# One change to a graph-network kernel on one core: half-size hot matrices in the walk, zero products ahead of a wait in the dense stage, 192 columns of a GAT head moved between engines

## The chip, the cores and the metric

The kernel runs on one core of one Trainium2 chip. The metric is the device time in microseconds (us), the median of three runs. A separate execution was taken by the hardware profiler; its times are the ones that rows below show. Engines are called PE (TensorE; PEld is its weight loading), DVE (VectorE), ACT (ScalarE), POOL (GpSimd) and SP (SyncE). L1204 is line 1204 of the kernel.

## The reference, cut to what matters

The inputs are a node matrix `x` (3125 x 96, float32) and 100,000 edges `src`, `dst`. Two graph layers stand between layer norms:

```python
# L0: attention over edges, 4 heads of 24 columns
scores = clip(einsum('ehd,ehd->eh', (x @ qW)[src], (x @ kW)[dst]), -10, 10)
w      = exp(scores) / (segment_sum(exp(scores), src)[src] + 1e-8)
res    = x + segment_sum(w[:, :, None] * (x @ vW)[dst], src)
x      = layernorm(x + res)
# L1: three GAT layers
h   = x @ W[l];  e = leaky_relu(alpha_s[src] + alpha_d[dst], 0.2)
x_l = relu(segment_sum(softmax over dst of e * h[src], dst) + b[l])
x   = layernorm(x + x_3)
```

The kernel never walks the edges one by one. It counts how many edges join each pair of nodes, and then treats both layers as dense sums over 3200 x 3200 node pairs (25 x 25 cells of 128 x 128), each pair weighted with its count.

## The kernel before

The program is written engine by engine; each engine has its own instruction list, and semaphores (`s_...`) order them. Nothing is scheduled by a planner: the order is that of the code. Four parts follow one another.

**Sort** (to about 310 us): the edges are sorted on DVE, with transposes on PE. The change does not touch it.

**Walk** (310 to 658 us): 1024 steps, in `WBLOCKS` = 64 blocks of `WB` = 16 steps. For each block DVE builds four one-hot ("hot") matrices per step, in bf16, with one comparison `is_equal` (L1204, 8192 columns): `hot` has two buffers of 16 steps each. PE multiplies them (L677): step `t` takes the matrices of its own step and of the step two back (`back`), so the first pair of steps of a block still reads the other buffer. Steps go to two running sums in turn (`x = t % 2`), in four PSUM banks. ACT copies each sum to `held` (L922, L924), and SP writes `held` to DRAM (`snaps`), one transfer of 512 KB per half of a block. DVE waits before each block until PE has finished the first step of each sum in the block before:

```python
for x in range(2):
    dve.wait_ge(s_step[x], SNAP * blk + SNAP + 1)   # s_step starts at 2 * SNAP = 16
```

**Dense stage** (about 660 to 1318 us): 125 steps, `NFC` = 5 chunks of `NB` = 25 row blocks. In a step DVE takes differences of snapshots as edge counts (`cnt`, L1230 to L1233), PE makes the scores of four heads (L685, `scores`), ACT takes exponentials (L931, L933, L935), DVE clips and multiplies with the counts (L1239, L1242, L1244), and PE adds the weighted values (L713, `sums`). POOL sends each `cnt` to DRAM by a transfer of its own queue (L532) and waits for it to land before the next one; SP loads the snapshots of later steps. PE's order in a chunk is scores of step n+1, then sums of step n, and the sums wait for DVE's L1244 of step n (semaphore `s_w`). At a chunk's end ACT copies the sums out (L942) after the last one, and PE clears the banks (L721).

**GAT layers** (three times, with a loop of 50 steps each, `GAT_STEPS`; 25 steps are 13 cells = 1664 columns wide, 25 are 12 cells = 1536 wide). In step n:

- PE turns the counts into columns (L821, `turn`, two steps ahead), and later adds `chosen` of four heads (L836), after DVE's and POOL's parts of step n.
- DVE makes heads 0, 1 and 2: `chosen = max(u_row, knee) * counts`, one instruction for each head (L1410, counts from PSUM).
- Head 3 (`SIDE`) goes another way: ACT copies the counts to SBUF (L1034, `c_side`), makes `max(u, knee)` as Relu with bias `-knee` (L1038) and Identity with bias `knee` (L1041), and POOL multiplies with `c_side` (L559).
- `chosen` has eight slots, four for each of two steps in turn. So ACT's L1038 and DVE's L1410 of step n wait until PE has added step n-2 (`s_head`).

## Time and profile before

| | |
|---|---|
| three runs | 2458.16, 2459.25, 2460.01 us; median 2459.25 |
| profiled execution, own time | 2459.26 us |
| its span from first to last instruction | 2457.6 us |
| DVE busy | 1986.0 us, 81% |
| PE busy | 1635.5 us, 67% |
| ACT busy | 1573.3 us, 64% |
| POOL busy | 619.9 us, 25% |
| chain that ended last | DVE 50%, PE 25%, issue 15%, ACT 8% |

The share of an engine is a mean over four parts with different limits, so the table says only that DVE is the engine that is busy longest, and the chain of work that ended last says that half of the time is DVE's and a quarter PE's. What a change in one part is worth has to be read from that part.

### The profile page before, as it was taken

The page shows a single profiled execution, that of the slowest core. Times are in us where ns is not written, and L with a number is a line of the kernel's source. Part 1 is how long each engine was busy: PE and PEld are TensorE (multiplying, and loading weights), DVE is VectorE, ACT ScalarE, POOL GpSimd, SP SyncE. Part 2 cuts the span into 40 slices and gives each one's busy share as a digit, 9 for nine tenths or more (in the row PEclk, how much of TensorE's full clock was granted, in tenths as well). Part 3 has the DMA queues.
Part 4 walks back from the last instruction along what each step waited for, and adds up shares of the span by engine and source line. Part 5 has one row for each costly group of instructions (what it writes and reads, how often), then busy time and mean ns, then how long its engine had stood idle before and what let it go on. Part 6 is the DMA issues. An engine that isn't in the chain of part 4 may idle for free.

```text
span 2457.6 us, 44678 instructions
## 1 busy us (share of the span) xinstructions
PE 1635.5 (67%) x15780; PEld 931.7 (38%) x15780; DVE 1986.0 (81%) x1592; ACT 1573.3 (64%) x2163; POOL 619.9 (25%) x297
## 2 busy tenths in 40 slices
PE   2432566767588888888884656665666665676663
PEld 2322266666544444444442422333422333332232
DVE  9787588888688888888887199996299995399996
ACT  1110056666667777777774588885588884688883
POOL 1000000000012121111110046563066562056651
PEclk7655799999978887878786789999799998799998
DMA  1000035444465555555551022220022220122220
GB/s 36 0 0 0 0 155 202 189 196 196 168 113 97 96 98 93 98 92 97 96 97 19 22 71 77 72 78 21 22 84 77 72 78 9 42 74 76 76 72 20
DMA packets 220491, 195.55 MB, mean 80 GB/s; under 512 B 103494, under 2 KB 184518, under 8 KB 220352
## 3 DMA queue, kind: packets, MB, share of 16 engines
q1 hardware_dynamic: 138352, 173.13, 22.0%
q0 software_dynamic: 82000, 20.49, 8.7%
q8 instruction: 98, 1.61, 0.3%
q14 instruction: 41, 0.34, 0.0%
HBM read 104.69 MB, written 88.85 MB: 79 GB/s over the span
## 4 chain that ended last, share of the span: by engine, by line
DVE 50%; PE 25%; issue 15%; ACT 8%; SPq 1%; DVEq 1%; DMA 0%; ACTq 0%; POOL 0%; POOLq 0%
DVE chosen L1410 23%; DVE hot L1204 11%; PE acc L685 7%; PE acc L713 6%; DVE key L1117 4%; DVE wts L1244 3%; DVE key L1118 3%; ACT wts L935 3%; ACT wts L933 3%; PE acc L773 2%; PE acc L677 2%; PE acc L605 2%; PE acc L836 1%; PE acc L764 1%; PE acc L614 1%
## 5 line engine op out<-in xcount | busy, mean ns | idle before, releaser
L1410 DVE SCALAR_TENSOR_TENSOR chosen<-u_row,knee,acc 128x1664 f32<-128x1664 f32 (+1 forms) x450 | 807.1, 1872 | 17.3 <-ACT c_side L1034 15.4
L559 POOL TENSOR_TENSOR chosen<-chosen,c_side 128x1664 f32<-128x1664 f32 (+1 forms) x150 | 486.4, 3243 | 442.0 <-ACT chosen L1041 442.0
L836 PE MATMUL acc<-chosen,v_sb 128*32 128x384 f32 (+1 forms) x4800 | 444.6, 512 | 13.4 <-DVE chosen L1410 12.2
L532 POOL DMA_DIRECT2D counts<-cnt x125 | 122.4, 979 | 1179.4 <-DVE cnt L1233 975.6
L685 PE MATMUL acc<-qk_all 32*128 32x512 f32 x2000 | 344.6, 562 | 10.3 <-ACT wts L931 2.9
L1204 DVE TENSOR_TENSOR hot<-stair,vals 128x8192 bf16<-128x8192 bf16 x64 | 283.2, 4425 | 61.8 <-PE acc L677 61.2
L821 PE MATMUL acc<-ident,c 128*128 128x128 bf16 x1875 | 137.4, 227 | 279.1 <-DVE chosen L1410 249.8
L677 PE MATMUL acc<-hot 128*128 128x128 bf16 x4096 | 241.7, 220 | 106.4 <-DVE hot L1204 106.4
L1038 ACT ACTIVATE chosen<-u_row,neg_knee 128x1664 f32<-128x1664 f32 (+1 forms) x150 | 244.4, 1629 | 97.5 <-PE acc L836 97.5
L685 PEld LDWEIGHTS acc<-qk_all 32*128 32x128 f32 x2000 | 203.4, 227 | 222.7 <-issue 152.1
L713 PE MATMUL acc<-wts,v_sb 128*32 128x320 f32 x2000 | 222.6, 577 | 84.9 <-DVE wts L1244 84.9
L677 PEld LDWEIGHTS acc<-hot 128*128 128x128 bf16 x4096 | 231.1, 98 | 117.1 <-issue 117.1
L821 PEld LDWEIGHTS acc<-ident,c 128*128 128x128 bf16 x1875 | 111.4, 101 | 383.5 <-DVE chosen L1410 351.6
L931 ACT ACTIVATE wts<-acc 128x1280 f32<-128x1280 f32 x125 | 154.6, 1237 | 156.3 <-PE acc L685 152.9
L1041 ACT ACTIVATE chosen<-chosen,knee 128x1664 f32<-128x1664 f32 (+1 forms) x150 | 244.4, 1630 | 4.9
L922 ACT COPY held<-acc 128x128 f32<-128x128 f32 x512 | 135.9, 265 | 162.8 <-PE acc L677 162.1
L1034 ACT COPY c_side<-acc 128x1664 bf16<-128x1664 bf16 (+1 forms) x150 | 221.0, 1473 | 16.5 <-PE acc L821 16.5
L836 PEld LDWEIGHTS acc<-chosen,v_sb 128*32 128x32 f32 x4800 | 143.1, 111 | 226.6 <-issue 193.7
L1242 DVE TENSOR_TENSOR wts<-wts,cnt 128x1280 f32<-128x1280 f32 x125 | 186.5, 1492 | 14.9
L1244 DVE SCALAR_TENSOR_TENSOR wts<-wts,cnt 128x1280 f32<-128x1280 f32 x125 | 186.0, 1488 | 9.9 <-ACT wts L935 9.7
L935 ACT ACTIVATE wts<-wts,minus 128x1280 f32<-128x1280 f32 x125 | 170.3, 1362 | 4.1
L933 ACT ACTIVATE wts<-acc,plus 128x1280 f32<-128x1280 f32 x125 | 165.3, 1322 | 0.0
(193 smaller groups left out, 1411.3 us busy)
## 6 DMA issues: line engine op xcount, KB each, us to landing
snaps<-held SPq DMA_DIRECT2D x128, 512.0 KB, 3.2
r_in<-snaps SPq DMA_DIRECT2D x626, 64.0 KB, 2.1
c<-counts SPq DMA_DIRECT2D x75, 416.0 KB, 3.2
c<-counts SPq DMA_DIRECT2D x75, 384.0 KB, 3.1
counts<-cnt POOLq DMA_DIRECT2D x125, 160.0 KB, 3.6
out_dram<-chosen SPq DMA_DIRECT2D x1, 1152.0 KB
edge<-in_src_dram SPq DMA_DIRECT2D x1, 390.6 KB
edge<-in_dst_dram SPq DMA_DIRECT2D x1, 390.6 KB
```

Source lines behind the costliest of these rows:

```text
L559: nc.gpsimd.tensor_tensor(out_w, out_w, c_side[:, n % 2, 0:w], ALU.mult).then_inc(s_pooled, 1)
L677: last = nc.tensor.matmul(acc[:, x + t // 2 % 2 * 2, 0:P], hot[:, kk, 2 * h, tt, :], hot[:, kk, 2 * h + 1, tt, :], start=False, stop=False ...
L685: return nc.tensor.matmul(psU[h // 2][:, to:to + w], qk_all[rows, 1, b * P:(b + 1) * P], qk_all[rows, 0, c * FC + at:c * FC + at + w], sta ...
L713: last = nc.tensor.matmul(psV[HS * h:HS * h + HS, half, :], v_sb[:, b, HS * h:HS * h + HS], wts[:, b % RING, h // 2, at:at + FC // 2], sta ...
L821: last = nc.tensor.transpose(psC[n % 2][:, k * P:(k + 1) * P], c16[:, n % GR, k * P:(k + 1) * P], ident16[:])
L836: last = nc.tensor.matmul(acc[HS * h:HS * h + HS, q, 0:w], h_sb[:, b, HS * h:HS * h + HS], chosen[:, (n * HEADS + h) % WS, q * w:(q + 1) * w],
L935: nc.scalar.activation(wts[:, j, 1, :], wts[:, j, 1, :], ACT.Exp, bias=minus10[:]).then_inc(s_exp, 1)
L1038: nc.scalar.activation(out_w, u_row[:, SIDE, GFROM[c] * P:GFROM[c] * P + w], ACT.Relu, bias=neg_knee[:, b:b + 1]).then_inc(s_lift, 1)
L1041: nc.scalar.activation(out_w, out_w, ACT.Identity, bias=knee[:, b, SIDE:SIDE + 1]).then_inc(s_lifted, 1)
L1204: nc.vector.tensor_tensor(hot[:, k].rearrange("p r t (j two) -> p (r t) j two", two=2), stair[:].rearrange("p (j two) -> p j two", two=2). ...
L1244: nc.vector.scalar_tensor_tensor(both(wts[:, j, 1, :]), both(wts[:, j, 1, :]), E_HI, times, ALU.min, ALU.mult).then_inc(s_w, 1)
L1410: nc.vector.scalar_tensor_tensor(chosen[:, (n * HEADS + h) % WS, 0:w], u_row[:, h, GFROM[c] * P:GFROM[c] * P + w], knee[:, b, h:h + 1], ps ...
```

## The change

Three edits, one in each of the last three parts.

1. Walk: `hot` has four buffers of 8 steps instead of two of 16. DVE fills one buffer with an instruction of half the size, and waits ahead of each until PE has done the first step of each sum three buffers back. PE waits for a buffer twice in a block.
2. Dense stage: between the scores of step n+1 and the sums of step n, PE issues `IDLE` = 3 products of a zero matrix (128 x 128) with 192 zero columns in float32. They add zero to columns 320 to 511 of the PSUM bank of the first half of the sums, which nothing reads. The clearing of the two banks at the start of a chunk is 512 columns wide instead of 320.
3. GAT loops: the last `EXTRA` = 192 columns of head 2 leave DVE's third instruction. ACT makes them with a narrow Relu and a narrow Identity, POOL multiplies them with `c_side` in an instruction of its own. POOL starts both products after ACT's last Identity.

```diff
-            vals = sb("vals", [P, WBLOCKS, 4, WB, 2], BF16, span)
+            vals = sb("vals", [P, 2 * WBLOCKS, 4, SNAP, 2], BF16, span)
-                hot = sb("hot", [P, 2, 4, WB, P], BF16, part)
+                hot = sb("hot", [P, 4, 4, SNAP, P], BF16, part)
...
+    IDLE = 3
+    EXTRA = 192
+        zero32 = zero16[:].bitcast(F32)
...
                         pool.wait_ge(s_lifted, f * len(GAT_STEPS) + n + 1)
                         out_w = chosen[:, (n * HEADS + SIDE) % WS, 0:w]
-                        nc.gpsimd.tensor_tensor(out_w, out_w, c_side[:, n % 2, 0:w], ALU.mult).then_inc(s_pooled, 1)
+                        nc.gpsimd.tensor_tensor(out_w, out_w, c_side[:, n % 2, 0:w], ALU.mult)
+                        out_v = chosen[:, (n * HEADS + SIDE - 1) % WS, w - EXTRA:w]
+                        nc.gpsimd.tensor_tensor(out_v, out_v, c_side[:, n % 2, w - EXTRA:w], ALU.mult).then_inc(s_pooled, 1)
...
-                    pe.wait_ge(s_hot, blk + 1)
                     for t in range(WB):
+                        if t % SNAP == 0:
+                            pe.wait_ge(s_hot, 2 * blk + t // SNAP + 1)
                         x = t % 2
-                        back = (k, t - 2) if t >= 2 else (1 - k, t - 2 + WB)
+                        at = 2 * k + t // SNAP
+                        back = (at, t % SNAP - 2) if t % SNAP >= 2 else ((at - 1) % 4, t % SNAP - 2 + SNAP)
...
-                    nc.tensor.matmul(psV[:, half, :], zero16[:, 0:P], zero16[:, 0:FC // 2], start=True, stop=False,
-                                     skip_group_check=True)
+                    nc.tensor.matmul(acc[:, 6 + half, :], zero16[:, 0:P], zero16[:], start=True, stop=False, skip_group_check=True)
                 for b in range(NB):
                     if not (last and b == NB - 1):
                         scores(c + (b + 1) // NB, (b + 1) % NB)
+
+                    for _ in range(IDLE):
+                        nc.tensor.matmul(acc[:, 6, FC // 2:], zero32[:, 0:P], zero32[:, 0:512 - FC // 2], start=False, stop=False,
+                                         skip_group_check=True)
                     sums(c, b)
...
-                        nc.scalar.activation(out_w, u_row[:, SIDE, GFROM[c] * P:GFROM[c] * P + w], ACT.Relu,
-                                             bias=neg_knee[:, b:b + 1]).then_inc(s_lift, 1)
-                        act.wait_ge(s_lift, m + 1)
-                        nc.scalar.activation(out_w, out_w, ACT.Identity, bias=knee[:, b, SIDE:SIDE + 1]).then_inc(s_lifted, 1)
+                        out_v = chosen[:, (n * HEADS + SIDE - 1) % WS, w - EXTRA:w]
+                        end = GFROM[c] * P + w
+                        nc.scalar.activation(out_w, u_row[:, SIDE, GFROM[c] * P:end], ACT.Relu, bias=neg_knee[:, 1, b:b + 1]).then_inc(s_lift, 1)
+                        nc.scalar.activation(out_v, u_row[:, SIDE - 1, end - EXTRA:end], ACT.Relu, bias=neg_knee[:, 0, b:b + 1]).then_inc(s_lift, 1)
+                        act.wait_ge(s_lift, 2 * m + 1)
+                        nc.scalar.activation(out_w, out_w, ACT.Identity, bias=knee[:, b, SIDE:SIDE + 1])
+                        act.wait_ge(s_lift, 2 * m + 2)
+                        nc.scalar.activation(out_v, out_v, ACT.Identity, bias=knee[:, b, SIDE - 1:SIDE]).then_inc(s_lifted, 1)
...
                     blk = i * 2 + k
-                    for x in range(2):
-
-                        dve.wait_ge(s_step[x], SNAP * blk + SNAP + 1)
-                    nc.vector.tensor_tensor(hot[:, k].rearrange("p r t (j two) -> p (r t) j two", two=2),
...
+                    for half in range(2):
+                        for x in range(2):
+
+                            dve.wait_ge(s_step[x], SNAP * blk + SNAP // 2 * (half + 1) + 1)
+                        nc.vector.tensor_tensor(hot[:, 2 * k + half].rearrange("p r t (j two) -> p (r t) j two", two=2),
...
                         for h in range(SIDE):
-                            nc.vector.scalar_tensor_tensor(chosen[:, (n * HEADS + h) % WS, 0:w],
-                                                           u_row[:, h, GFROM[c] * P:GFROM[c] * P + w], knee[:, b, h:h + 1],
-                                                           psC[n % 2][:, 0:w], ALU.max, ALU.mult).then_inc(s_chosen, 1)
+                            v = w if h < SIDE - 1 else w - EXTRA
+                            nc.vector.scalar_tensor_tensor(chosen[:, (n * HEADS + h) % WS, 0:v],
+                                                           u_row[:, h, GFROM[c] * P:GFROM[c] * P + v], knee[:, b, h:h + 1],
+                                                           psC[n % 2][:, 0:v], ALU.max, ALU.mult).then_inc(s_chosen, 1)
```

The line numbers of the changed kernel differ from those of the kernel before (L1221 there is L1204 here, for example); the rows below carry each program's own. First place, DVE in the walk's loop, before: two comparisons of 16 steps in a pass of the loop, each behind waits for PE's two step counters.

```order
L1196 MEMSET hot 128x4x128 [waits s_chain]
L1198 UNCONDITIONAL_BRANCH [waits s_chain]
L1198 ISA
L1204 ISA [waits s_step1,s_step0]
L1204 TENSOR_TENSOR hot<-stair,vals 128x8192
L1203 ISA
```

And of the change:

```order
L1212 MEMSET hot 128x4x128 [waits s_chain]
L1214 UNCONDITIONAL_BRANCH [waits s_chain]
L1214 ISA
L1221 ISA [waits s_step1,s_step0]
L1221 TENSOR_TENSOR hot<-stair,vals 128x4096
L1220 REGISTER_ALU
```

The instruction is half as wide, the waits ahead of each are of the same kind, and a pass of the loop holds four of them instead of two. Second place, PE at the start of a dense chunk, before: the clearing, the scores of the next step, the sums of this one.

```order
L721 MATMUL acc<-zero 128x320 x2
L685 MATMUL acc<-qk_all 128x512 x2
L685 MATMUL acc<-qk_all 128x128
L685 MATMUL acc<-qk_all 128x512 x2
L685 MATMUL acc<-qk_all 128x128 x3
L713 MATMUL acc<-wts,v_sb 32x320 x8
```

And of the change:

```order
L730 MATMUL acc<-zero 128x512 x2
L694 MATMUL acc<-qk_all 128x512 x2
L694 MATMUL acc<-qk_all 128x128
L694 MATMUL acc<-qk_all 128x512 x2
L694 MATMUL acc<-qk_all 128x128 x3
L736 MATMUL acc<-zero 128x192 x3
L722 MATMUL acc<-wts,v_sb 32x320 x8
```

Three zero products now stand between scores and sums, ahead of the place where PE waits. Third place, ACT at the start of a GAT loop, before (`gain` and `knee` are made once ahead of the loop):

```order
L1017 ACTIVATE gain<-neg_as 128x100 [waits s_sc]
L1018 ACTIVATE knee<-neg_as 128x100
L1034 COPY c_side<-acc 128x1664 [waits s_pooled,s_ct]
L1038 ACTIVATE chosen<-u_row,neg_knee 128x1664 [waits s_head]
L1041 ACTIVATE chosen<-chosen,knee 128x1664 [waits s_lift]
```

And of the change:

```order
L1046 COPY c_side<-acc 128x1664 [waits s_pooled,s_ct]
L1052 ACTIVATE chosen<-u_row,neg_knee 128x1664 [waits s_head]
L1053 ACTIVATE chosen<-u_row,neg_knee 128x192
L1054 ISA
L1055 ACTIVATE chosen<-chosen,knee 128x1664 [waits s_lift]
L1056 REGISTER_ALU
L1057 ACTIVATE chosen<-chosen,knee 128x192 [waits s_lift]
```

Each wide activation is followed by a narrow one; the narrow Relu stands between the wide Relu and the wide Identity that waits for it, and POOL's start waits for the last narrow Identity.

## Rows read from the trace of the kernel before

**Rows 1.** Stretches: us, PE, PEld, DVE, ACT, POOL busy (x), clock share, DMA share, GB/s.

```profile
310.10:658.50 348.40, 241.93 (x4099) 231.06 (x4096) 285.77 (x65) 232.30 (x1024) 0.00 (x0) 0.99 0.48 190
674.40:1318.10 643.70, 554.89 (x3976) 263.30 (x3976) 555.77 (x522) 472.05 (x373) 121.17 (x124) 0.81 0.57 95
815.30:828.80 13.50, 10.19 (x103) 5.45 (x100) 13.10 (x13) 11.47 (x10) 2.12 (x3) 1.00 0.47 83
1186.40:1203.40 17.00, 15.57 (x86) 7.39 (x82) 11.08 (x11) 11.14 (x10) 2.60 (x3) 0.50 0.45 75
```

**Rows 2.** Timeline of the walk: start, us, engine, line [idle before <-releaser].

```profile
402.20 4.42 DVE L1204 TENSOR_TENSOR hot<-stair,vals 128x8192 bf16<-128x8192 bf16 x1 [0.96 <-PE acc L677]
...
406.75 3.75 PE L677 MATMUL acc<-hot 128*128 128x128 bf16 x64 [1.65 <-DVE hot L1204]
...
407.59 4.42 DVE L1204 TENSOR_TENSOR hot<-stair,vals 128x8192 bf16<-128x8192 bf16 x1 [0.96 <-PE acc L677]
```

**Rows 3.** Dense stage, DVE's last instruction of two successive steps.

```profile
819.83 1.48 DVE L1244 SCALAR_TENSOR_TENSOR wts<-wts,cnt 128x1280 f32<-128x1280 f32 x1
...
824.32 1.49 DVE L1244 SCALAR_TENSOR_TENSOR wts<-wts,cnt 128x1280 f32<-128x1280 f32 x1
```

**Rows 4.** Dense stage, PE's scores and sums of the same steps.

```profile
822.58 1.96 PE L685 MATMUL acc<-qk_all 32*128 32x512 f32 x16
825.86 1.28 PE L713 MATMUL acc<-wts,v_sb 128*32 128x320 f32 x16 [1.32 <-DVE wts L1244]
```

**Rows 5.** Dense stage, PE's sums and scores in the stretch from 1186 us.

```profile
1194.81 2.36 PE L713 MATMUL acc<-wts,v_sb 128*32 128x320 f32 x16
1197.10 3.42 PE L685 MATMUL acc<-qk_all 32*128 32x512 f32 x16
```

**Rows 6.** Dense stage, DVE at the start of a chunk.

```profile
1190.30 0.83 DVE L1239 TENSOR_SCALAR wts<-wts 128x1280 f32<-128x1280 f32 x1 [3.43 <-ACT wts L931]
```

**Rows 7.** Dense stage, POOL's transfers: first and last of eight successive issues.

```profile
818.27 0.87 POOL L532 DMA_DIRECT2D counts<-cnt  x1 [5.72 <-DVE cnt L1233]
...
851.77 0.87 POOL L532 DMA_DIRECT2D counts<-cnt  x1 [3.78 <-issue]
```

**Rows 8.** GAT layers by line and shape: xcount | busy us, mean ns | idle before.

```profile
L1410 DVE SCALAR_TENSOR_TENSOR chosen<-u_row,knee,acc 128x1664 f32<-128x1664 f32 x225 | 418.6, 1939 | 11.9 <-ACT c_side L1034 10.4 <-PE acc L836 1.4
L1410 DVE SCALAR_TENSOR_TENSOR chosen<-u_row,knee,acc 128x1536 f32<-128x1536 f32 x225 | 388.8, 1805 | 5.4 <-ACT c_side L1034 4.9 <-PE acc L836 0.4
L559 POOL TENSOR_TENSOR chosen<-chosen,c_side 128x1664 f32<-128x1664 f32 x75 | 252.4, 3365 | 281.9 <-ACT chosen L1041 281.9
L559 POOL TENSOR_TENSOR chosen<-chosen,c_side 128x1536 f32<-128x1536 f32 x75 | 234.0, 3120 | 160.1 <-ACT chosen L1041 160.1
...
L1041 ACT ACTIVATE chosen<-chosen,knee 128x1664 f32<-128x1664 f32 x75 | 126.2, 1683 | 2.4
...
L1041 ACT ACTIVATE chosen<-chosen,knee 128x1536 f32<-128x1536 f32 x75 | 118.2, 1576 | 2.4
```

**Rows 9.** Timeline of one GAT step, 1664 columns.

```profile
1488.97 1.68 ACT L1038 ACTIVATE chosen<-u_row,neg_knee 128x1664 f32<-128x1664 f32 x1 [0.75 <-PE acc L836]
...
1490.68 1.68 ACT L1041 ACTIVATE chosen<-chosen,knee 128x1664 f32<-128x1664 f32 x1
...
1492.27 1.53 ACT L1034 COPY c_side<-acc 128x1664 bf16<-128x1664 bf16 x1
1492.51 3.36 POOL L559 TENSOR_TENSOR chosen<-chosen,c_side 128x1664 f32<-128x1664 f32 x1 [2.21 <-ACT chosen L1041]
...
1497.05 3.00 PE L836 MATMUL acc<-chosen,v_sb 128*32 128x416 f32 x32
...
1500.12 1.68 ACT L1038 ACTIVATE chosen<-u_row,neg_knee 128x1664 f32<-128x1664 f32 x1 [0.75 <-PE acc L836]
```

**Rows 10.** DVE by line in 1423.5 to 1427.0 us, ahead of POOL's first product.

```profile
L1410 DVE SCALAR_TENSOR_TENSOR chosen<-u_row,knee,acc 128x1664 f32<-128x1664 f32 x2 | 3.8, 1945 | 3.5 <-ACT c_side L1034 3.5
```

More of the change, by code:

```diff
@@ L203, in build @@
             gain = sb("gain", [P, NB, HEADS], F32, span)
-            neg_knee = sb("neg_knee", [P, NB], F32, span)
+            neg_knee = sb("neg_knee", [P, 2, NB], F32, span)
             c16 = sb("c16", [P, GR, GCMAX], BF16, span)
@@ L668, in _ @@
                     blk = i * 2 + k
-                    pe.wait_ge(s_hot, blk + 1)
                     for t in range(WB):
+                        if t % SNAP == 0:
+                            pe.wait_ge(s_hot, 2 * blk + t // SNAP + 1)
                         x = t % 2
-                        back = (k, t - 2) if t >= 2 else (1 - k, t - 2 + WB)
+                        at = 2 * k + t // SNAP
+                        back = (at, t % SNAP - 2) if t % SNAP >= 2 else ((at - 1) % 4, t % SNAP - 2 + SNAP)
                         pe.wait_ge(s_snap[x], SNAP * blk + t // 2 + 1)
-                        for kk, tt in (back, (k, t)):
+                        for kk, tt in (back, (at, t % SNAP)):
                             for h in range(2):
@@ L1189, in twice @@
             def twice(ap):
-                return ap.rearrange("p (b t) -> p b t", t=WB).unsqueeze(3).to_broadcast([P, WBLOCKS, WB, 2])
+                return ap.rearrange("p (b t) -> p b t", t=SNAP).unsqueeze(3).to_broadcast([P, 2 * WBLOCKS, SNAP, 2])
             for h in range(2):
@@ L1194, in _ @@
                 link(nc.vector.tensor_copy(by_step[:, 1, h], twice(got[:, h, :])))
-            link(nc.vector.memset(hot[:, 1, :, WB - 2:WB, :], 0.0))
+            link(nc.vector.memset(hot[:, 3, :, SNAP - 2:SNAP, :], 0.0))
             dve.sem_inc(s_prep, 1)
@@ L1200, in _ @@
                     blk = i * 2 + k
-                    for x in range(2):
-                        dve.wait_ge(s_step[x], SNAP * blk + SNAP + 1)
-                    nc.vector.tensor_tensor(hot[:, k].rearrange("p r t (j two) -> p (r t) j two", two=2),
-                                            stair[:].rearrange("p (j two) -> p j two", two=2).unsqueeze(1)
-                                            .to_broadcast([P, 4 * WB, P // 2, 2]),
-                                            vals[:, bass.ds(blk, 1)].rearrange("p b r t two -> p (b r t) two").unsqueeze(2)
-                                            .to_broadcast([P, 4 * WB, P // 2, 2]), ALU.is_equal).then_inc(s_hot, 1)
+                    for half in range(2):
+                        for x in range(2):
+                            dve.wait_ge(s_step[x], SNAP * blk + SNAP // 2 * (half + 1) + 1)
+                        nc.vector.tensor_tensor(hot[:, 2 * k + half].rearrange("p r t (j two) -> p (r t) j two", two=2),
+                                                stair[:].rearrange("p (j two) -> p j two", two=2).unsqueeze(1)
+                                                .to_broadcast([P, 4 * SNAP, P // 2, 2]),
+                                                vals[:, bass.ds(2 * blk + half, 1)].rearrange("p b r t two -> p (b r t) two").unsqueeze(2)
+                                                .to_broadcast([P, 4 * SNAP, P // 2, 2]), ALU.is_equal).then_inc(s_hot, 1)
             dve.wait_ge(s_pe, len(G4))
@@ L1396, in _ @@
                     dve.wait_ge(s_sce, 2 * f + 2)
-                    nc.vector.tensor_scalar(neg_knee[:], one(knee[:].rearrange("p b h -> p h b")[:, SIDE:SIDE + 1, :]), -1.0, None, ALU.mult
+                    nc.vector.tensor_scalar(neg_knee[:], knee[:].rearrange("p b h -> p h b")[:, SIDE - 1:SIDE + 1, :], -1.0, None, ALU.mult
                                             ).then_inc(s_sc, 1)
```

## The prediction, as it was put on record

> **What bounds the kernel now.** I read the page's table of engines first, then the stretches [rows 1], then the timeline of each part that is edited. DVE is busy 81% of the span, but what makes the time differs in the three parts.
>
> In the walk a block takes 5.39 us from one comparison to the next [rows 2]: 4.42 us for the comparison, 0.96 us in which DVE stands idle and PE has to begin the block. DVE waits for PE's first two steps, and those wait for the comparison's end. So the two engines pass the work to and fro, and neither is full: over the walk DVE is busy 286 of 348 us, PE 242, ACT 232 [rows 1].
>
> In the dense stage 125 steps take about 644 us [rows 1], 5.15 us each. While PE's granted clock is 1.00 (2.4 GHz), a step takes 4.49 us [rows 3], and DVE is busy 13.1 of 13.5 us [rows 1]: it sets the pace, and PE stands idle 1.32 us ahead of each sums [rows 4]. But the granted clock of the stage is 0.81 [rows 1]: PE is put down to 1.2 GHz again and again. There the sums take 2.36 us instead of 1.28 and the scores 3.42 instead of 1.96 [rows 4, 5], 5.8 us together, over DVE's 4.49. In the stretch at 0.50 [rows 1] PE is busy 15.6 of 17 us and DVE 11.1.
>
> In the GAT loops DVE is full: 225 instructions of 1664 columns with 11.9 us of idle time in all [rows 8]. ACT stands idle 0.75 us in a step, waiting for PE, and POOL 2.21 us [rows 9].
>
> **The walk's edit.** Each half comparison waits for a first pair of steps three buffers back, where PE was long ago, so DVE's 0.96 us should go. What is late next? PE, ACT and DRAM writes: in a walk of 285 us PE would be 85% busy, ACT 82%, and the DMA share would rise from 0.48 to 0.59 [rows 1]. None is full.
>
> The price of the half comparison is not in the trace. Below, with no fixed part, it is 4.42 / 2 = 2.21 us. The nearest DVE row with two widths is L1410: 1939 and 1805 ns for 128 columns' difference, 1.05 ns a column, so about 0.20 us is fixed [rows 8]; with that, half is (4.42 + 0.20) / 2 = 2.31. I take 2.29. Successive DVE instructions start 0.08 us before the one ahead ends (three of 1.94 us in a step of 5.575 us, half of the 11.15 us between the two L1038 in rows 9 that are two steps apart) [rows 8, 9]. So a half starts every 2.21 us, a block every 4.42, and 64 blocks save 64 x (5.39 - 4.42) = 62 us. PE's piece after the last comparison is half of 3.75 us [rows 2], which saves 1.9; a slower clock at the first pieces gives about 1 back. **Walk: -63.** Bounds: -72 (no fixed part) and -33, if each of the 128 waits costs a hand-over like the one from DVE to PE, 0.13 us (406.75 less the end at 406.62) [rows 2], with no overlap: 2.44 us a half.
>
> **The dense stage's edit.** Three float32 products of 192 columns. In the sums eight products of 320 columns, four side by side, take 1.28 us at clock 1.00, in four passes (x16 is eight products in two instructions each) [rows 4]: 0.32 us a pass, so 192 columns 0.19, and 3 x 2 = 6 passes 1.15 us. The trace has no product of this shape between these two; below, without the drain at the end, passes start 0.27 us apart and six cost 0.97. Both fit in the 1.32 us of idle time ahead of the sums, so at 2.4 GHz the products delay nothing. At 1.2 GHz six cost 2.36 / 4 x 0.6 x 6 = 2.1 us, and PE's step becomes 2.36 + 3.42 + 2.1 = 7.9 us [rows 5]: that is what it costs when the cover is gone.
>
> What would they bring? With them PE works about 4.4 of 4.49 us. Ahead of a fall of the clock the engine had stood idle in every step, as rows 4 show; in the walk, with PE at work 3.75 of 5.39 us, it was granted 0.99 [rows 1, 2]. How much the chip wants these rows don't say; I take it that PE without idle time keeps 2.4 GHz. Then 120 ordinary steps take 4.50 us = 540. Four chunk borders stay, since they are a chain and no lack of clock: DVE waits 3.43 us there [rows 6], which makes 7.9 us of a step; with sums at 1.28 us about 7.5, together 30. The last step's tail is 4 us. At the stage's start and after each border PE will still begin at 1.2 GHz: one step of 7.9 us or a part of it, 2.5 us lost at each of five places = 12. Sum 586 against 644: **dense -58.** Bounds: -70 with nothing lost at the borders; on the other side POOL. Its chain (issue, landing, issue) is not held up by DVE between 818.27 and 851.77 and needs 33.5 us for seven steps, 4.79 each [rows 7]. If that were its pace at 4.50, DVE would run out of free `cnt` buffers, and 120 steps cost 35 us more. Two of those seven landings were late; without them the chain has 4.5 us, so I count POOL as just hidden.
>
> **The GAT edit.** DVE loses 192 columns of one instruction: 192 x 1.05 ns = 0.20 us, so its step falls from 5.575 to 5.375 us, for 150 steps 30 us in all. ACT gets two narrow activations. L1041 with 1683 and 1576 ns gives 0.84 ns a column and 0.29 us fixed [rows 8], so each lasts 0.45 us; the next starts 0.09 before the end (1490.68 + 1.68 against 1492.27 [rows 9]), so each costs 0.36. The narrow Relu also fills the 0.12 us that ACT now loses between Relu and Identity (1.71 us apart, against 1.59 to the copy [rows 9]). ACT's work rises from 4.83 (5.575 - 0.75) to about 5.4 us, as long as DVE's step.
>
> The time is not set by either. A slot of `chosen` goes round: ACT's Relu and Identity, POOL, PE's sums, then ACT again, two steps on. Now: 1488.97 to 1492.36 on ACT (3.39), 0.15 to POOL, 3.36 there, 0.07 to PE, 3.00, and 0.07 to the next Relu [rows 9] (both 0.07 are the gap from 1500.05 to 1500.12) = 10.04 us for two steps, hidden under 11.15. After: ACT's last Identity ends 1.59 + 0.36 + 1.59 + 0.45 = 3.99 us after the first Relu's start, 0.60 later. POOL starts only then and has a second product: 3365 and 3120 ns give 1.91 ns a column and 0.18 us fixed, so 0.55 us; I count 0.45 for some overlap. The ring is 10.04 + 0.60 + 0.45 = 11.09 us, 5.54 a step, over DVE's 5.375. The gain on the wide steps is 0.03 x 75 = 2.6 us. On 1536 columns the ring is 0.69 us shorter (0.107 twice on ACT, 0.245 on POOL, 3.00 x 32/416 = 0.23 on PE), 10.40 or 5.20 a step, against 5.175 now (three times 1805 less 0.08): a loss of 1.9 us. **GAT: 0.** Bounds: -30, with the narrow instructions nearly free (0.16 us, no fixed part: the ring falls under DVE's step), and +27, with none overlapped and the fixed part paid in full (ring 11.46 and 10.77).
>
> One rule speaks against this edit by another way: the Trainium skill (Perfetto Trace Analysis, section Optimizing Scalar/DVE Operations) says that GpSimd and VectorE share an SBUF read port, so that moving work between those two might not help. The trace does not agree for this instruction: L1410 took 1945 ns ahead of POOL's first product [rows 10] and 1939 over the layers [rows 8], with POOL at work more than half of the time. By the rule the term would be about +52 (the port rival below), by the rows 0.
>
> **Sum.** The profiled execution's own time, 2459.26 us (span 2457.6), is that of the median, 2459.25. 2459 - 63 - 58 + 0 = **2338 us**.
>
> **The rivals.**
> - *The ring in GAT does not bind.* If narrow instructions cost half of what I count, DVE sets the step: -30. 2308 us. For it: small DVE and ACT instructions overlap; against: ACT, too, would be as full as DVE.
> - *POOL's transfers set the dense step* at 4.79: +35, 2373 us. For it: the eight issues in rows 7; against: two late landings make it.
> - *The products don't lift the clock.* If the level still alternates in the shares of 0.81 (62% at 2.4 GHz, 38% at 1.2), steps take 1 / (0.62 / 4.5 + 0.38 / 7.9) = 5.4 us against 5.15: +31 in the stage, 2427 us. For it: the scores keep PE at work too, and the clock fell.
> - *The walk keeps a wait*, 2.44 us a half: -33 instead of -63, 2368 us.
> - *Port.* DVE stops while POOL's second product reads: 0.55 x 150 = 82 us on DVE, 52 over the forecast, 2390 us. Rows 10 speak against it.
> - *Slower than before.* The clock stays at 1.2 GHz through the stage, since PE at 7.9 us a step is its own brake: 120 x 3.4 = 408 over the forecast, 2746 us. It decides from where a step takes 5.15 + 63 / 125 = 5.65 us, about half of the stage at 1.2 GHz. Against it: today it climbs back out of every such stretch, with less work on PE.
>
> **How the numbers follow.** Forecast 0.48, with its own range of 2321 to 2355; GAT's ring not binding 0.15; POOL 0.14; clock not lifted 0.10; walk's wait 0.07; port 0.03; slower 0.03. A range of 2306 to 2378 holds the first three and the walk's wait, 0.84 less what lies at its edges, about 0.8. No change within 0.2%, about what a measurement of this kernel can tell, needs two of the misses together: 0.01. Slower 0.03, faster 0.96.
>
> **What would show it.** Walk: comparisons of 2.2 to 2.3 us that start 2.21 apart, no idle time by PE, span about 285. Dense: clock 0.95 or more, steps 4.50, the products 1.0 to 1.15 us, PE's wait ahead of the sums still there but short; POOL's DMA waits tell that rival. GAT: wide steps of about 5.54, PE's sums released by POOL instead of DVE, DVE idle 0.17 us a step with PE as releaser. The prediction is wrong if the dense clock stays near 0.81, or if a GAT step takes 5.38.

## The result, and the profile after

The changed kernel took 2398.87 us (median of four runs, 2396.94 to 2401.95) beside 2459.29 before (2458.16 to 2460.01): a ratio of 0.9756, 95% interval 0.9739 to 0.9773. So it is faster by 60 us, where 121 were forecast, and lies 21 us above the range. By part, from the traces (spans 2457.6 and 2397.8 us):

| part | before, us | after, us | difference | forecast |
|---|---|---|---|---|
| walk, first comparison to PE's end | 348.3 | 284.0 | -64.3 | -63 |
| dense stage, first L1244 / L1261 to the last one's start | 639.9 | 578.7 | -61.2 | -58 |
| three GAT loops, first L1410 / L1428 to the last one's end | 814.0 | 875.3 | +61.3 | 0 |
| what lies before, between and after them | | | +4.4 | |

Two terms came within 4 us of what was worked out. The third is the miss. The view of stretches of the changed kernel: walk, dense stage, then the three GAT loops (us, busy time of PE, PEld, DVE, ACT, POOL with counts, share of the full clock granted, DMA share, GB/s; [rows 1] before):

```profile
310.75:594.79 284.04, 252.12 (x4098) 231.16 (x4096) 284.04 (x129) 235.49 (x1023) 0.00 (x0) 0.99 0.59 233
610.71:1193.40 582.69, 551.31 (x4720) 315.27 (x4720) 546.41 (x522) 472.98 (x374) 108.10 (x124) 0.98 0.63 105
1296.64:1585.81 289.17, 200.27 (x2159) 84.14 (x2163) 261.44 (x150) 258.50 (x250) 184.99 (x99) 0.91 0.22 67
1674.76:1967.91 293.15, 204.27 (x2159) 85.46 (x2163) 261.44 (x150) 258.47 (x250) 184.89 (x99) 0.90 0.22 66
2057.23:2350.23 293.00, 204.00 (x2159) 85.42 (x2163) 261.44 (x150) 258.43 (x250) 184.92 (x99) 0.90 0.22 66
```

The same view of the first GAT loop of the kernel before:

```profile
1423.60:1694.48 270.88, 183.39 (x2167) 80.67 (x2167) 269.02 (x150) 231.33 (x150) 162.15 (x50) 0.98 0.24 72
```

In the walk DVE is busy for the whole of its 284 us. In the dense stage the clock is 0.98 instead of 0.81. In a GAT loop DVE has 7.6 us less to do, as the edit meant it, but the loop takes 18 to 22 us more, PE is busy 17 to 21 us longer with the same products, and its clock is 0.90 instead of 0.98.

The walk by line and shape of the changed kernel (count | busy us, mean ns | idle time before; [rows 2] before):

```profile
L1221 DVE TENSOR_TENSOR hot<-stair,vals 128x4096 bf16<-128x4096 bf16 x128 | 282.0, 2291 | 0.5 <-DVE hot L1212 0.5
```

A half comparison lasts 2.291 us, and DVE does not wait. The dense stage, timeline of one step (start, us, engine, line [idle time before it]; [rows 3, 4] before):

```profile
824.44 1.49 DVE L1261 SCALAR_TENSOR_TENSOR wts<-wts,cnt 128x1280 f32<-128x1280 f32 x1
...
827.19 1.96 PE L694 MATMUL acc<-qk_all 32*128 32x512 f32 x16
...
828.93 1.49 DVE L1261 SCALAR_TENSOR_TENSOR wts<-wts,cnt 128x1280 f32<-128x1280 f32 x1
829.08 1.24 PE L736 MATMUL acc<-zero 128*128 128x192 f32 x6
...
830.47 1.28 PE L722 MATMUL acc<-wts,v_sb 128*32 128x320 f32 x16
```

The step is 4.49 us, the three products take 1.24 us and fill most of the place of the 1.32 us of idle time. At a chunk border DVE waits 2.58 us instead of 3.43 ([rows 6] before):

```profile
727.26 0.83 DVE L1256 TENSOR_SCALAR wts<-wts 128x1280 f32<-128x1280 f32 x1 [2.58 <-ACT wts L943]
```

The GAT layers by line and shape ([rows 8] before):

```profile
L1428 DVE SCALAR_TENSOR_TENSOR chosen<-u_row,knee,acc 128x1664 f32<-128x1664 f32 x150 | 285.2, 1943 | 46.2 <-PE acc L848 35.8 <-ACT c_side L1046 10.4
...
L1428 DVE SCALAR_TENSOR_TENSOR chosen<-u_row,knee,acc 128x1472 f32<-128x1472 f32 x75 | 130.6, 1741 | 0.0
...
L566 POOL TENSOR_TENSOR chosen<-chosen,c_side 128x192 f32<-128x192 f32 x150 | 82.5, 550 | 0.0
...
L1057 ACT ACTIVATE chosen<-chosen,knee 128x192 f32<-128x192 f32 x150 | 66.0, 440 | 0.0
...
L848 PE MATMUL acc<-chosen,v_sb 128*32 128x416 f32 x2400 | 257.3, 576 | 86.2 <-POOL chosen L566 86.2
```

The prices of the instructions are those forecast: 0.55 us on POOL, 0.44 on ACT, 0.20 us less on DVE (1943 - 1741 ns). PE's sums now wait for POOL, as forecast. What was not forecast is that the sums themselves are longer: 576 ns of one product in the mean, 524 before. The timeline of four steps of the second loop shows where:

```profile
1700.93 3.00 PE L848 MATMUL acc<-chosen,v_sb 128*32 128x416 f32 x32 [1.43 <-POOL chosen L566]
...
1704.30 0.90 PE L833 MATMUL acc<-ident,c 128*128 128x128 bf16 x13 [0.37 <-DVE chosen L1428]
...
1706.72 4.70 PE L848 MATMUL acc<-chosen,v_sb 128*32 128x416 f32 x32 [1.53 <-POOL chosen L566]
...
1711.35 0.90 PE L833 MATMUL acc<-ident,c 128*128 128x128 bf16 x13
...
1711.49 1.68 ACT L1052 ACTIVATE chosen<-u_row,neg_knee 128x1664 f32<-128x1664 f32 x1 [2.11 <-PE acc L848]
1711.56 9.18 DVE L1428 SCALAR_TENSOR_TENSOR chosen<-u_row,knee,acc 128x1664 f32<-128x1664 f32 x5 [1.94 <-PE acc L848]
1712.18 3.00 PE L848 MATMUL acc<-chosen,v_sb 128*32 128x416 f32 x32
...
1717.08 0.90 PE L833 MATMUL acc<-ident,c 128*128 128x128 bf16 x13 [1.90 <-DVE chosen L1428]
```

At 1706.72 the sums take 4.70 us, since most of them run at 1.2 GHz. ACT then waits 2.11 us and DVE 1.94 us for them, and the step takes 7.4 us instead of 5.7. PE does the next sums at once and then stands idle 1.90 us, until DVE, which was held up, has caught up. In this loop every fourth step of 1664 columns is such a step.

### The profile page after: what moved, and what is told of

Its sections match the earlier page's. It is cut to its first block, busy times and chain, and to the rows that moved or that the text cites. A ratio compares the mean times of both kernels' runs of the same rounds, so it can differ in the third digit from the quotient of the medians.

```text
span 2397.8 us, 47248 instructions
## 1 busy us (share of the span) xinstructions
PE 1706.5 (71%) x16530; PEld 1000.5 (42%) x16530; DVE 1952.7 (81%) x1656; ACT 1658.4 (69%) x2463; POOL 682.1 (28%) x447
## 4 chain that ended last, share of the span: by engine, by line
issue 33%; DVE 31%; PE 23%; ACT 6%; POOL 3%; SPq 1%; DVEq 1%; DMA 0%; ACTq 0%; POOLq 0%
PE acc L848 7%; DVE wts L1261 6%; DVE hot L1221 6%; PE acc L686 5%; DVE key L1133 4%; DVE wts L1256 4%; DVE key L1134 3%; DVE cnt L1250 3%; POOL chosen L566 3%; PE acc L785 2%; ACT chosen L1057 2%; PE acc L612 2%; PE acc L776 1%; PE acc L694 1%; PE acc L722 1%
## 5 line engine op out<-in xcount | busy, mean ns | idle before, releaser
L1428 DVE SCALAR_TENSOR_TENSOR chosen<-u_row,knee,acc 128x1664 f32<-128x1664 f32 (+3 forms) x450 | 784.3, 1809 | 101.4 <-PE acc L848 75.4
L848 PE MATMUL acc<-chosen,v_sb 128*32 128x384 f32 (+1 forms) x4800 | 500.1, 564 | 174.1 <-POOL chosen L566 171.1
L537 POOL DMA_DIRECT2D counts<-cnt x125 | 109.3, 874 | 1068.5 <-DVE cnt L1250 884.0
L848 PEld LDWEIGHTS acc<-chosen,v_sb 128*32 128x32 f32 x4800 | 155.1, 120 | 434.0 <-issue 233.9
L1221 DVE TENSOR_TENSOR hot<-stair,vals 128x4096 bf16<-128x4096 bf16 x128 | 282.0, 2291 | 0.5 <-DVE hot L1212 0.5
L686 PE MATMUL acc<-hot 128*128 128x128 bf16 x4096 | 251.9, 221 | 31.9 <-DVE hot L1221 31.5
L694 PE MATMUL acc<-qk_all 32*128 32x512 f32 x2000 | 250.5, 474 | 8.0 <-ACT wts L943 2.9
L694 PEld LDWEIGHTS acc<-qk_all 32*128 32x128 f32 x2000 | 145.0, 186 | 154.6 <-issue 118.0
L1261 DVE SCALAR_TENSOR_TENSOR wts<-wts,cnt 128x1280 f32<-128x1280 f32 x125 | 185.6, 1485 | 1.4 <-ACT wts L947 1.4
L722 PE MATMUL acc<-wts,v_sb 128*32 128x320 f32 x2000 | 164.1, 447 | 27.0 <-DVE wts L1261 14.3
```

Of the source, the lines that this page charges most:

```text
L686: last = nc.tensor.matmul(acc[:, x + t // 2 % 2 * 2, 0:P], hot[:, kk, 2 * h, tt, :], hot[:, kk, 2 * h + 1, tt, :], start=False, stop=False ...
L694: return nc.tensor.matmul(psU[h // 2][:, to:to + w], qk_all[rows, 1, b * P:(b + 1) * P], qk_all[rows, 0, c * FC + at:c * FC + at + w], sta ...
L722: last = nc.tensor.matmul(psV[HS * h:HS * h + HS, half, :], v_sb[:, b, HS * h:HS * h + HS], wts[:, b % RING, h // 2, at:at + FC // 2], sta ...
L848: last = nc.tensor.matmul(acc[HS * h:HS * h + HS, q, 0:w], h_sb[:, b, HS * h:HS * h + HS], chosen[:, (n * HEADS + h) % WS, q * w:(q + 1) * w],
L1221: nc.vector.tensor_tensor(hot[:, 2 * k + half].rearrange("p r t (j two) -> p (r t) j two", two=2), stair[:].rearrange("p (j two) -> p j tw ...
L1261: nc.vector.scalar_tensor_tensor(both(wts[:, j, 1, :]), both(wts[:, j, 1, :]), E_HI, times, ALU.min, ALU.mult).then_inc(s_w, 1)
```

## The experiments

All of them change the kernel after, but `gat_only`, which starts from the kernel before. Each was timed in three rounds and one profiled execution. First the edits apart.

**no_gat**: the two blocks of the GAT edit taken back (narrow instructions of ACT and POOL, the shorter instruction of DVE).

```diff
-                            v = w if h < SIDE - 1 else w - EXTRA
-                            nc.vector.scalar_tensor_tensor(chosen[:, (n * HEADS + h) % WS, 0:v],
+                            nc.vector.scalar_tensor_tensor(chosen[:, (n * HEADS + h) % WS, 0:w],
...
-                        nc.gpsimd.tensor_tensor(out_v, out_v, c_side[:, n % 2, w - EXTRA:w], ALU.mult).then_inc(s_pooled, 1)
```

> The changed kernel with the GAT loops of before: the edits of the walk and of the dense stage alone. Theory A (the whole miss lies in the GAT edit: its ring of ScalarE, GpSimd and TensorE binds, TensorE then waits for GpSimd ahead of its sums, and in that pattern its granted clock falls, which lengthens the sums inside the ring): the GAT loops return to 271 us each and a granted clock of 0.97 to 0.98, the time is 2399 - 61 = 2338 us, within 4. Theory B (the dense stage's added products on TensorE are paid for later with a lower clock): the GAT loops show 0.91 without their edit too; the sums of 3.0 us become 5.3 in a tenth of the steps, but the ring has 1.1 us of slack, so some 2345 to 2399 us.

**gat_only**: the same blocks put into the kernel before.

> The kernel before with the GAT edit alone. Theory A: loops of 289 to 293 us at a granted clock of 0.90 to 0.91, 2459 + 61 = 2520 us, within 5. Theory B: the clock in the GAT loops is 0.97 to 0.98, and the loops take what the prediction counted, 271 us, so 2459 us within 5.

Measured: `no_gat` 2332.33 us (ratio 0.9484, 0.9468 to 0.9500), loops of 272 to 273 us at 0.95 to 0.97; `gat_only` 2531.22 us (1.0291, 1.0274 to 1.0308), loops of 293.2 to 293.3 us at 0.90. So the GAT edit alone costs 66.5 us on top of the other two and 72 us by itself, and the dense stage's products have no part in it: theory B falls. Theory A's numbers are off by 6 and 11 us, more than it allowed for, on the side of a dearer GAT edit.

**gat_fill**: keep PE at work ahead of the sums.

```diff
+                        for _ in range(6):
+                            nc.tensor.matmul(acc[:, 3, 416:512], zero32[:, 0:P], zero32[:, 0:96], start=False, stop=False,
+                                             skip_group_check=True)
                         pe.wait_ge(s_chosen, (f * len(GAT_STEPS) + n + 1) * SIDE)
                         pe.wait_ge(s_pooled, f * len(GAT_STEPS) + n + 3)
```

> The changed kernel with six float32 products of zeros by 96 columns on TensorE in every GAT step, between the transposes and the wait ahead of the sums, into columns that nothing reads: about 1.25 us of the 1.5 us in which TensorE now waits for GpSimd. Theory A: the granted clock in the GAT loops goes to 0.97 or more, the ring runs at its counted 5.54 and 5.20 us a step, the loops fall to about 271 us, the time to about 2340 us. Theory C (the ring itself is longer than counted, at 2.4 GHz too, since even and odd steps get out of pace; the lower clock is only a result): the clock may rise, the steps stay at 5.8 us, the time at 2399 us, or above it where the products delay the sums.

Measured: 2347.90 us (0.9542, 0.9526 to 0.9558), loops of 275.4 to 275.8 us. The first loop, then PE's timeline within it:

```profile
1296.34:1571.75 275.41, 253.09 (x2755) 150.50 (x2755) 261.43 (x150) 258.69 (x250) 185.43 (x99) 0.97 0.24 71
```

```profile
1362.11 3.00 PE L851 MATMUL acc<-chosen,v_sb 128*32 128x416 f32 x32 [0.17 <-POOL chosen L566]
...
1365.79 1.53 PE L844 MATMUL acc<-zero 128*128 128x96 f32 x12
1367.41 3.00 PE L851 MATMUL acc<-chosen,v_sb 128*32 128x416 f32 x32
...
1373.21 2.30 PE L851 MATMUL acc<-chosen,v_sb 128*32 128x416 f32 x24 [0.17 <-POOL chosen L566]
```

Added work on PE makes the kernel 51 us faster. With the clock kept, two steps take 1373.21 - 1362.11 = 11.10 us, where the prediction counted 11.09 for its ring. Theory C falls. The loops stay 4.6 us over the 271 expected: a loop's second step (8.07 to 8.48 us; before, 5.58 in two loops and 7.07 in the third) and the step at the border between the two widths (8.55 us, 6.90 before) are longer. Part of the first is the products' own cost, since the clock is still at 1.2 GHz there: without them, in the kernel after, the same step takes 7.19 to 7.56 us.

**early**: let POOL begin its wide product when the wide Identity has ended.

```diff
-                        nc.scalar.activation(out_w, out_w, ACT.Identity, bias=knee[:, b, SIDE:SIDE + 1])
+                        nc.scalar.activation(out_w, out_w, ACT.Identity, bias=knee[:, b, SIDE:SIDE + 1]).then_inc(s_lifted, 1)
...
-                        pool.wait_ge(s_lifted, f * len(GAT_STEPS) + n + 1)
+                        pool.wait_ge(s_lifted, 2 * (f * len(GAT_STEPS) + n) + 1)
```

> The changed kernel with a semaphore step of its own for the wide Identity, so that GpSimd begins its wide product when that has ended, and not 0.36 us later when the narrow Identity has ended too. The ring is 11.09 - 0.36 = 10.73 us for two wide steps and 10.04 for two narrow ones, 5.37 and 5.02 a step, beside 5.375 and 4.975 on VectorE. Theory A, with the clock kept since TensorE no longer waits long for GpSimd: loops of about 262 us, 2399 - 90 = 2309 us; if the clock still falls (the ring is as long as VectorE's step and has no slack), the saving is 0.18 us a step, 27 us: 2372 us. Theory C: 2372 us. Theory D (VectorE is slowed by GpSimd's second product over a shared port): VectorE's instructions longer than 1.95 us and no gain at all, 2399 us.

Measured: 2333.05 us (0.9481, 0.9466 to 0.9497), between the two numbers of theory A; C and D fall. The wide steps of a loop are 5.38 us with the clock at 1.00, except the second, of 11.1 to 11.3 us. POOL's row there says why (the first of a loop; 1300.60 in the kernel after, at nearly the same place):

```profile
1304.21 3.34 POOL L564 TENSOR_TENSOR chosen<-chosen,c_side 128x1664 f32<-128x1664 f32 x1 [46.80 <-issue]
```

It waited for nothing that the profile shows, though its input was ready from 1299.68 on.

**early2**: as `early`, with one semaphore for each Identity in place of the doubled count.

```diff
-                        pool.wait_ge(s_lifted, 2 * (f * len(GAT_STEPS) + n) + 2)
+                        pool.wait_ge(s_thin, f * len(GAT_STEPS) + n + 1)
```

> As the run named early, but with a semaphore for each of the two Identities, where early counted both on one by twice the step's number. In early GpSimd began its first product of a loop 4.5 us late and one step took 11.2 us; if the doubled counts did that, the step falls to some 7 us: loops of 265 us, total 2333 - 13 = 2320 us. If GpSimd is late for the second wait in itself, 2333 us.

**early2_fill**: `early2` with four of the products of `gat_fill`.

> early2 with four products of zeros by 96 columns on TensorE in every GAT step, between the transposes and the wait ahead of the sums. Theory A: the half clock that early still shows at the start of a loop and behind the border of the two chunks is shorter (one or two steps of 6.8 to 7.5 us become 5.0 to 5.5): loops of 261 to 263 us, total 2310 us. Theory C: no gain over early2.

Measured: `early2` 2317.32 us (0.9425, 0.9410 to 0.9441), `early2_fill` 2319.68 us (0.9434, 0.9418 to 0.9450): no gain from the products on top, against theory A's 2310. `early2`, second loop, and PE's timeline in the first:

```profile
1645.06:1912.02 266.96, 188.55 (x2155) 81.41 (x2159) 260.37 (x150) 258.51 (x250) 185.66 (x99) 0.96 0.25 73
```

```profile
1396.57 3.00 PE L850 MATMUL acc<-chosen,v_sb 128*32 128x416 f32 x32 [1.13 <-POOL chosen L568]
1399.91 0.90 PE L835 MATMUL acc<-ident,c 128*128 128x128 bf16 x13 [0.35 <-DVE chosen L1430]
1401.88 3.00 PE L850 MATMUL acc<-chosen,v_sb 128*32 128x416 f32 x32 [1.07 <-POOL chosen L568]
```

PE still waits for POOL in each step, 1.1 us, and keeps its 2.4 GHz. It does so without slack: the ring is counted at 10.73 us beside 10.75 on DVE, and the narrow steps, 5.02 and 5.05 us in turn beside DVE's 4.975, go at the ring's pace, for over 100 us on end at a clock of 1.00. The late start is gone. This is the fastest version here: the GAT edit is then worth 2332.3 - 2317.3 = 15 us.

**pool_late**: the GAT loops of before, and nothing but a longer ring.

```diff
+                        side = chosen[:, (n * HEADS + SIDE) % WS, 0:432]
+                        nc.gpsimd.tensor_tensor(side, side, zero16[:, 0:432], ALU.add).then_inc(s_same, 1)
+                        pool.wait_ge(s_same, f * len(GAT_STEPS) + n + 1)
                         nc.gpsimd.tensor_tensor(out_w, out_w, c_side[:, n % 2, 0:w], ALU.mult).then_inc(s_pooled, 1)
```

> Walk and dense edits with the GAT loops of before, and in each GAT step one more product on GpSimd ahead of its own: it adds zeros to 432 columns of the third head, about 1.1 us with its wait. None of the GAT edit's work on ScalarE or VectorE is there. The ring becomes 10.04 + 1.1 = 11.14 us for two wide steps beside 11.15 on VectorE, so the step would stay 5.575 us, and only the place of TensorE's idle time moves: about 1 us of it from ahead of the transposes to ahead of the sums. Theory A (TensorE's wait for GpSimd ahead of the sums, in a ring without slack, is what lets its clock fall and makes that cost time): granted clock of the loops 0.90 to 0.93, sums of 4.6 us and more in some steps, loops of 285 to 293 us, total 2372 to 2394 us. Theory E (it takes the shorter VectorE step or the narrow ScalarE instructions; the wait alone does nothing): clock 0.96 to 0.98, loops of 272 to 276 us, total 2332 to 2342 us.

**late_fill**: `pool_late` with the six products of `gat_fill`.

> The run named pool_late with six products of zeros by 96 columns on TensorE in every GAT step, between the transposes and the wait ahead of the sums, about 1.5 us. Theory A (in pool_late GpSimd's added product alone costs next to nothing and the rest is TensorE's clock): granted clock in the GAT loops 0.97, steps of 5.58 us on 1664 columns and 5.22 on 1536, loops of 273 to 277 us instead of 303 to 313, total 2335 to 2347 us instead of 2438. Theory C (a ring without slack falls out of step and loses the time with or without the clock): loops of 295 us or more, total above 2400 us.

Measured: `pool_late` 2438.20 us (0.9903, 0.9865 to 0.9941; single runs from 2423 to 2449), `late_fill` 2347.28 us (0.9535, 0.9519 to 0.9551). The second loop of each, `pool_late` first:

```profile
1684.48:1997.57 313.09, 225.80 (x2155) 89.72 (x2159) 270.95 (x150) 231.26 (x150) 210.47 (x100) 0.81 0.22 62
```

```profile
1661.77:1937.67 275.90, 252.06 (x2757) 149.30 (x2757) 269.94 (x150) 231.75 (x150) 210.54 (x100) 0.98 0.24 71
```

1.08 us on POOL, in a ring that was counted to have no slack left and yet not to be longer than DVE's wide steps (11.14 us beside 11.15), costs 106 us over `no_gat`; with the clock held it costs 15, in loops of 275.5 to 275.9 us as theory A had it, so theory C falls here too. Theory E falls: none of the GAT edit's own instructions is needed. The cost went past theory A's upper end, 2394 us.

**one_piece**: the transposes moved behind the two waits.

```diff
-                        if n + 2 < len(GAT_STEPS):
-                            turn(n + 2, *GAT_STEPS[n + 2])
...
                         pe.wait_ge(s_pooled, f * len(GAT_STEPS) + n + 3)
+                        if n + 2 < len(GAT_STEPS):
+                            turn(n + 2, *GAT_STEPS[n + 2])
```

> The changed kernel with TensorE's transposes for the step after next moved behind its two waits, directly ahead of the sums, so that all its work of a step (0.9 and 3.0 us) lies together and its idle time in one piece. That puts 0.9 us into the ring: 11.99 us for two wide steps and 11.3 for two narrow ones, 6.0 and 5.65 a step. Theory A1 (the clock falls since the idle time is split into two pieces): clock 0.97 in the loops, loops of 297 us, total 2415 us. Theory A2 (it falls because TensorE stands idle for a large enough part of a step; now 2.1 of 6.0 us): clock 0.90 or lower, sums of 4.7 us in some steps, loops of 310 us or more, total 2455 us or more.

Measured: 2546.73 us (1.0348, 1.0331 to 1.0366), loops of 340 us at 0.81. PE's timeline:

```profile
1334.98 3.99 PE L848 MATMUL acc<-chosen,v_sb 128*32 128x416 f32 x32
...
1339.74 3.00 PE L848 MATMUL acc<-chosen,v_sb 128*32 128x416 f32 x32
1347.24 1.55 PE L833 MATMUL acc<-ident,c 128*128 128x128 bf16 x13 [4.50 <-POOL chosen L566]
```

The steps come in pairs: two sums back to back, then 4.50 us of idle time, then work that begins at 1.2 GHz. Keeping PE's work of a step together does not help (A1 falls); this longer ring gathers the idle time of two steps in one place. A2's bounds hold, but the share of idle time is not enough to tell when the clock falls: in the loops of before PE is idle 1.74 of 5.58 us at 2.4 GHz, where A2 counted 2.1 of 6.0.

**late_200** and **late_320**: `pool_late` with 200 and 320 columns in place of 432.

> pool_late with 200 columns in GpSimd's added product instead of 432: 0.56 us and 0.08 for its wait. The ring is 10.68 us for two wide steps and 9.99 for two narrow ones, beside 11.15 and 10.35 on VectorE: 0.47 and 0.36 us of slack, where pool_late had none and the GAT loops of before 1.11. Theory S (slack decides: after the half clock that every loop begins with, steps get out of pace, and a ring with slack takes that up again before the clock falls anew): clock 0.96 or more, loops of 272 to 276 us, total 2332 to 2342 us. Theory W (the wait for GpSimd ahead of the sums lowers the clock in itself, however short): clock below 0.93, loops of 285 us or more, total above 2370 us.

> As late_200 with 320 columns: 0.79 + 0.08 us, ring 10.91 and 10.22 us, slack 0.24 and 0.13. Theory S: disturbances die out more slowly, clock between 0.92 and 0.96, total 2342 to 2365 us. Theory W: above 2390 us.

Measured: 2362.42 us (0.9608, 0.9592 to 0.9624) and 2389.30 us (0.9716, 0.9670 to 0.9761). Neither theory's numbers hold. The loops of `late_320` took 287, 284 and 301 us at 0.90, 0.92 and 0.84. `late_200`, loops one and two:

```profile
1295.81:1569.44 273.63, 186.24 (x2167) 81.37 (x2167) 269.19 (x150) 231.09 (x150) 189.85 (x100) 0.97 0.25 71
1657.07:1941.61 284.54, 205.41 (x2167) 87.72 (x2167) 270.18 (x150) 230.06 (x150) 189.72 (x100) 0.90 0.24 68
```

The same code runs in two patterns. In the first loop the half clock of the first steps dies out: from the third step on, all steps of 1664 columns take 5.58 us at 1.00, and soon all of PE's idle time, 1.74 us, lies ahead of the transposes. In the second, 5.58 and 5.9 or 6.8 us alternate through all of them, and sums of 3.8 to 4.7 us stand in every second step. In the settled steps of the first loop PE does not wait for POOL, so they say nothing of theory W; it falls by `early2`, which has 1.1 us of that wait in each step at 2.4 GHz. Theory S is not borne out either. With 0.47 us of slack on wide steps one loop of three settled, and on the narrow steps of `late_320`, with 0.13 us, all three settled at 5.17 us within eight steps. Slack by itself does not sort these runs.

**idle0** and **idle1**: `no_gat` with none and with one of the three products in the dense step.

```diff
-    IDLE = 3
+    IDLE = 0
```

> Walk and dense edits with none of the three products in a dense step (the wider clearing at a chunk's start stays), and the GAT loops of before: in effect the walk's edit alone. If the products are what lifts the clock of the dense stage: granted clock 0.81 and 640 us there, total 2332 + 64 = 2396 us, which is also 2459 - 63, the walk's term by itself. If the walk's edit has a share in the dense stage's gain: clock above 0.85, total below 2385 us.

> As idle0 with one product in a dense step, 0.4 of the 1.3 us in which TensorE waits. If what counts is that next to no idle time is left ahead of the sums, the clock stays at about 0.81 and the total at 2396 us. If each product counts, the clock is about 0.87 and the total some 2375 us. If a short stretch less of idle time is enough, 0.98 and 2332 us.

Measured: 2388.93 us (0.9718, 0.9689 to 0.9747; two single runs at 2382 to 2383, two at 2395 to 2396) and 2333.39 us (0.9482, 0.9466 to 0.9498). The dense stage of `idle0`, then of `idle1`:

```profile
610.79:1241.65 630.86, 527.08 (x3972) 249.65 (x3976) 554.25 (x522) 472.49 (x374) 120.12 (x124) 0.84 0.59 97
```

```profile
610.02:1192.03 582.01, 475.92 (x4220) 234.91 (x4224) 547.15 (x522) 472.58 (x374) 108.34 (x124) 0.97 0.64 105
```

`idle0` fits neither of its expectations: two executions lie near 2396, the other two, with the profiled one among them, 14 us lower. One product, which leaves PE 0.8 us of idle time in a step, brings all that three do. PE's timeline in `idle0`:

```profile
908.56 1.28 PE L720 MATMUL acc<-wts,v_sb 128*32 128x320 f32 x16 [1.32 <-DVE wts L1255]
...
917.61 1.45 PE L720 MATMUL acc<-wts,v_sb 128*32 128x320 f32 x16 [1.39 <-DVE wts L1255]
918.99 3.42 PE L692 MATMUL acc<-qk_all 32*128 32x512 f32 x16
```

Here steps of 4.49 us with about 1.32 us of idle time run at 2.4 GHz, ten of them in a row, until the clock falls at a step with 1.39; from there on falls follow one another to the chunk's end. The 1.39 us does not make the fall: one of the ten, with its sums at 895.09 us, had 1.39 too.

## Why the prediction was right in two terms and wrong in the third

**Walk, -63: right.** A half lasts 2.291 us (2.29 forecast, a choice between the 2.21 and 2.31 that were worked out), no wait took its place, the DMA share rose to the 0.59 that was worked out. In `idle0`, without the other two edits, the profiled execution (2383 us) lies 76 us under that of before; its trace puts 64 of them into the walk and 13 into the dense stage (626.9 us), where some stretches kept the clock.

**Dense stage, -58: right in size, measured -61.** The step is 4.49, the clock 0.98, the borders 7.48 us (7.5 forecast). POOL's transfers did not set the pace. `no_gat` against `idle0` shows that the products do most of it, 2388.9 - 2332.3 = 57 us. The 13 us that the profiled execution of `idle0` saved in this stage without any product were not forecast, and their cause is open; that the term comes so near is in part luck. The reason was too strong as well: it took PE without idle time to keep 2.4 GHz, and `idle1` ran at 0.97 with 0.8 us of idle time in a step.

**GAT, 0: wrong, measured +61.** The step that failed is the one that set PE's sums in the ring at 3.00 us (and 2.79 on 1536 columns), that is, at the clock of before. The rest of that working held: the prices, the releaser, and the ring's length (11.10 us measured against 11.09 where the clock is kept, in steps of 5.38 and 5.7 us in turn). The ring had lost its slack, the 1.1 us by which DVE's 11.15 us for two steps exceeded the ring's 10.04, and two things followed that were not counted. The larger is the clock: the loops shrink from 875.3 to 826.9 us when products fill PE's waits, so 48 us of the 61. The other 13 are longer steps at each loop's start and border; some 3 of them are the products' own cost in `gat_fill`. With slack such a delay costs little: in the third loop of before, sums of 4.22 us in place of 3.00 made a step 5.74 us instead of 5.58.

How these two hang together is shown only in part. Every loop begins at 1.2 GHz, before the change too. Slow sums delay ACT and DVE. In the loops of before the ring catches up within some steps, and then all of PE's idle time, 1.74 us, lies ahead of the transposes. In the kernel after PE waits in two places, up to 0.37 us ahead of the transposes and 1.4 to 1.5 ahead of the sums, each fall of the clock makes a wide step 1.7 us longer, and the falls go on. `pool_late` shows the cost without any of the edit's own work, `late_fill` and `gat_fill` show it gone with the clock, and `early2`, with 0.36 us taken out of the ring, shows it gone except at a loop's start, border and end.

What brings the next fall is not shown. The delay that the last one left does not explain it alone. The first loop of the kernel after ran eleven steps, 65 us, at 2.4 GHz with these same waits before the clock fell again, and in the second loop the fall at 1707 us comes at the ordinary waits of 0.37 and 1.53 us, not at the 1.90 and 1.52 that the slow step before it had left. Slack alone does not explain it either, by `early2`, `late_200` and `late_320`. What the chip asks for exactly before it lowers the clock is not settled by these runs: PE stood idle 1.74 us in every step of the loops of before and kept 2.4 GHz, and lost it elsewhere after less.

**The rivals.** That the ring does not bind (2308 us) came true only in the wide steps of `early` and `early2` (5.38 us, DVE's pace). The port rival stays refuted: DVE's wide instruction takes 1943 ns beside 1939 before, with POOL busy 23 us more in each loop. The Trainium skill (Perfetto Trace Analysis, section Optimizing Scalar/DVE Operations) says that work moved between GpSimd and VectorE may gain nothing because they share a read port. This case does not show that, by the 1943 ns and by the 15 us that `early2` gains from work moved in part to POOL. No rival had the clock in the GAT loops, though the prediction used that very effect in the dense stage.

The swing itself has its like in the Trainium skill (TensorE: Matmul & The Clock Gate, section A second HAM failure mode: psum-queue depth-cycling), which tells of a kernel whose short idle stretches between groups of products made the clock go up and down. The trace agrees: in the kernel after, PE's idle stretches of 0.4 to 1.9 us go with a granted clock that goes between 1.0 and 0.5. They need not: `early2` has stretches of 0.35 and 1.1 us in each step at 1.00.

## What to carry to other kernels

When an edit lengthens a ring of engines through TensorE, count what slow sums do to it at 1.2 GHz, not only whether the ring fits at 2.4, and look at the granted clock of every loop that the edit touches. If work must be moved into such a ring, start the next engine at the first moment its input is ready (`early2`, 15 us gained where the same work cost 66), or fill TensorE's waits with products that nothing reads (51 us back). One such product in a wait may be enough (`idle1`), so try the smallest: where the clock is low they cost time themselves (the second step of a loop takes 7.7 to 7.9 us in `early2_fill`, 7.1 to 7.3 in `early2`).

## What the runs showed of the hardware that was not expected

- A loop can settle in more than one pattern: the same one ran at 0.97 and 273.6 us and at 0.90 and 284.5 us within one execution (`late_200`).
- The same waits of PE go with and without a fall of its clock: in the kernel after, 0.35 and 1.5 us went with 65 us at 2.4 GHz in the first loop and with a fall every 24 us through the wide steps of the second.
- Three products of zeros by 192 columns in float32 take 1.24 us, one 0.59 with its tail, twelve instructions of 96 columns 1.53 us at 2.4 GHz.
- POOL began a loop 4.5 us late when its waits counted on one semaphore by twice the step's number, with 46.80 us put down to issue; with two semaphores this was gone (13 us over three loops expected of it, 2333.05 - 2317.32 = 16 measured). Why the doubled count costs this was not tried.
